# Mixture of experts on tokens sorted by expert through memory, inside a two-pass macaron block

**Profile.** One profiled execution on the slowest core, in us unless ns is written; L12 is line 12 of the kernel. 1 busy time (PEld: TensorE's weight loads), 2 busy tenths in 40 slices (PEclk: granted clock), 3 DMA queues, 4 the chain that ended last, 5 costly groups with the idle time before them and its releaser, 6 DMA issues. The chain is left out here.

```text
span 1525.0 us, 29830 instructions
## 1 busy us (share of the span) xinstructions
PE 1321.7 (87%) x9664; PEld 969.9 (64%) x9664; DVE 1143.9 (75%) x2756; ACT 813.2 (53%) x1897; POOL 834.1 (55%) x1215
## 2 busy tenths in 40 slices
PE   2798999986999997889988895599999996999998
PEld 1466666654777776767766674356666664777776
DVE  4577778743888885999999985457868862788886
ACT  0154555552555555777777773135545553455555
POOL 3365666643677773443344433346656643677775
PEclk9788999996999998999999998559979997899999
DMA  5222322210000000000000000213222220000000
GB/s 180 57 49 45 79 60 58 60 30 1 0 1 1 0 1 0 1 1 1 0 0 0 0 2 1 55 42 72 61 58 58 60 58 2 1 8 14 7 14 14
DMA packets 38837, 44.01 MB, mean 29 GB/s; under 512 B 2432, under 2 KB 33344, under 8 KB 38464
## 3 DMA queue, kind: packets, MB, share of 16 engines
q1 hardware_dynamic: 38720, 42.53, 12.6%
HBM read 5.82 MB, written 2.10 MB: 5 GB/s over the span
## 5 line engine op out<-in xcount | busy, mean ns | idle before, releaser
L417 ACT ACTIVATE mla_pr<-mla_st 128x512 f32<-128x512 f32 x384 | 208.4, 595 | 220.8 <-PE mla_st L643 220.5
L858 POOL TENSOR_TENSOR moe_h_lo<-moe_h,moe_h_hi 128x512 fp32r<-128x512 f32 x192 | 258.1, 1357 | 98.9 <-ACT moe_h_hi L882 97.5
L532 DVE TENSOR_REDUCE mla_mx<-mla_mxp 128x2 f32<-128x512 f32 (+1 forms) x384 | 246.7, 683 | 77.2 <-PE mla_mxp L667 69.8
L384 POOL TENSOR_SCALAR_AFFINE_SELECT mla_pr<-mla_pr 128x256 f32<-128x256 f32 (+1 forms) x384 | 183.8, 491 | 190.8 <-ACT mla_pr L417 180.3
L882 ACT ACTIVATE moe_h_hi<-moe_h 128x512 fp32r<-128x512 f32 x256 | 161.6, 631 | 184.4 <-DVE moe_h L972 182.0
L972 DVE TENSOR_SCALAR moe_h<-moe_hp,weights 128x512 f32<-128x512 f32 x192 | 142.1, 746 | 54.6 <-PE moe_hp L1009 54.1
L655 PE MATMUL mla_mxp<-neg,ident_bf 128*128 128x256 bf16 (+1 forms) x384 | 110.3, 344 | 21.0 <-DVE mla_mx L532 18.4
L1273 ACT ACTIVATE mqa_pr<-mqa_s,mqa_nmax 128x256 f32<-128x256 f32 x256 | 118.3, 471 | 13.0 <-DVE mqa_nmax L1354 11.8
L667 PE MATMUL mla_mxp<-stack 60*128 60x256 f32 (+1 forms) x1024 | 117.6, 332 | 0.0
L1363 DVE TENSOR_SCALAR mqa_pr<-mqa_pr,mqa_recs 128x256 f32<-128x256 f32 x256 | 112.0, 478 | 4.5
L667 PEld LDWEIGHTS mla_mxp<-stack 60*128 60x128 f32 x1024 | 79.8, 206 | 55.3 <-issue 48.5
(11 more groups left out here) (154 smaller groups left out, 3026.2 us busy)
## 6 DMA issues: line engine op xcount, KB each, us to landing
stack<-mla_parts SPq DMA_DIRECT2D x128, 256.0 KB, 4.1
out<-X SPq DMA_DIRECT2D x8, 256.0 KB, 2.3
U<-in_w SPq DMA_DIRECT2D x1, 1024.0 KB, 10.6
mla_w_raw<-in_w SPq DMA_DIRECT2D x1, 1024.0 KB, 7.0
weights<-in_weights SPq DMA_DIRECT2D x1, 877.5 KB, 8.6
X<-in_x SPq DMA_DIRECT2D x1, 512.0 KB, 3.8
stack<-mla_mt_hi SPq DMA_DIRECT2D x32, 16.0 KB
stack<-mla_mt_lo SPq DMA_DIRECT2D x32, 16.0 KB
```

Source lines behind the costliest of these rows:

```text
L384: ins = pool.affine_select(out=view, in_=view, compare_op=ALU.is_ge, fill=0.0, base=0, pattern=[[0, heads], [1, P]], channel_multiplier=-1)
L417: act.activation(pr[:, 2 * v + half, :], st[half][:, :], ACT.Exp, scale=MSCALE)\
L532: dve.tensor_reduce(mx[b % 2][:, t, half * HH + h:half * HH + h + heads], heads_of(mxp[half], v), AX.X, ALU.max, negate=True).then_inc(S.m ...
L858: pool.tensor_tensor(h_lo[r][:, :], h[r][:, :], h_hi[r][:, :].bitcast(F32), ALU.subtract)\
```

**Old kernel.**

| | before |
|---|---|
| median of 3 runs | 1534.91 us (1520.65 to 1540.52) |
| profiled execution / its span | 1526.78 us / 1525.0 us |
| PE busy | 1321.7 us (87%) |
| DVE busy | 1143.9 us (75%) |
| POOL busy | 834.1 us (55%) |
| ACT busy | 813.2 us (53%) |
| DMA moved | 44.01 MB |

**Reference program.**

```python
def moe(x, gate_w, gate_b, W1, b1, W2, b2):
    logits = x @ gate_w.T + gate_b
    top = jnp.argmax(logits, axis=-1)
    onehot = jax.nn.one_hot(top, N_EXPERTS, dtype=x.dtype)          # 4 experts
    h = jax.nn.relu(jnp.einsum('btd,ehd->bteh', x, W1) + b1)        # 128 -> 512
    y = jnp.einsum('bteh,edh->bted', h, W2) + b2                    # 512 -> 128
    return jnp.einsum('bted,bte->btd', y, onehot)
# in _L0_ffn_ref:
x = x + mla_attention(rmsnorm(x, norm1_w), ...)
x = x + moe(rmsnorm(x, norm2_w), gate_w, gate_b, W1, b1, W2, b2)
# whole:
x = x + 0.5 * _L0_ffn_ref(_layernorm(x), ...)
x = x + _L0_attn_ref(_layernorm(x), ...)
x = x + 0.5 * _L0_ffn_ref(_layernorm(x), ...)
```

**Change tried.** The gate, the choice of the expert and each token's place among the tokens of its expert are computed in the mla stage, per sequence. GpSimd scatters each token as a row (normalised input, residual, token number) to a sorted array in memory, with one region of 4096 rows per expert. The moe stage makes a table of 11 chunks of 512 rows, one expert each; for every chunk it loads rows and that expert's weights, computes in float32 without splitting, and scatters the result by token number to memory. The mqa stage loads X from there. The splitting of weights, the one-hot sums and the tiles U and w hi/lo are gone. Ahead of the first scatter, SP fills the first 512 rows of each region of both arrays with rows whose token numbers lie out of bounds.

In the mla stage (VectorE, TensorE and GpSimd parts, cut):

```diff
+FIRST_STEP, LAST_STEP = -4, NB + 3
+            def scatter_rows(b):
+                ...
+                for k in range(KT):
+                    pool.indirect_dma_start(out=T.sorted_rows[base // NB][:, :],
+                                            out_offset=bass.IndirectOffsetOnAxis(ap=pos[b % 2][:, k:k + 1], axis=0),
+                                            in_=rows[b % 2][:, k, :], in_offset=None).then_inc(S.sorted[b % 2], 16)
...
+            def squares(b):        # ACT: 2 Square with row sums
+            def norm_sums(b):      # ACT: 2 scaled copies into rows
+            def residual(b):       # DVE: 0.5 U + X into rows
+            def choose(b):         # DVE: 7 small operations on [128, 2, 4]
+            def place(b):          # DVE: 5 small operations on [128, 2, 4]
...
+                elif kind == "gate_t":
+                    pe.wait_ge(S.xn, n(b))
+                    for k in range(KT):
+                        ins = pe.transpose(bank[:, k * P:(k + 1) * P], rows[b % 2][:, k, ROW_X:ROW_X + D], T.ident[:, :])
+                elif kind == "gate":
+                    ...
+                        ins = pe.matmul(bank[:, k * NE:(k + 1) * NE], xgT[:, k * P:(k + 1) * P], T.gate[:, :], ...)
+                elif kind == "rank":
+                    pe.wait_ge(S.pick, n(b) * PICK)
+                    ...
```

The new moe stage:

```diff
+        @block.sync
+            sp.wait_ge(S.table, (phase + 1) * TABLE)
+            for c in range(CHUNKS):
+                buf = c % 2
+                r = sp.value_load(table[0:1, 0, c:c + 1], ...)
+                e = sp.value_load(table[0:1, 1, c:c + 1], ...)
+                if c >= 2:
+                    sp.wait_ge(S.stored, written(c - 2))
+                    sp.wait_ge(S.xt_ready[buf], nb(c - 2))
+                    sp.wait_ge(S.out, n(c - 2))
+                sp.dma_start(rows[buf][:, :, :], T.sorted_rows[phase][bass.ds(r, CN), :]...).then_inc(S.rows[buf], 16)
+                if c >= 2:
+                    sp.wait_ge(S.h_used[HC - 1], n(c - 2))
+                    sp.wait_ge(S.h[HC - 1], n(c - 2))
+                sp.dma_start(w[buf][:, :], T.experts[bass.ds(e, P), :]).then_inc(S.w[buf], 16)
...
+        @block.gpsimd
+            for c in range(CHUNKS):
+                pool.wait_ge(S.out, n(c))
+                if c:
+                    pool.wait_ge(S.stored, written(c - 1))
+                for k in range(CT):
+                    pool.indirect_dma_start(out=dst, ..., in_=o[buf][:, k, :], ...).then_inc(S.stored, 16)
...
+            def finish(c):         # DVE, after hidden(c + 1, 0)
+                dve.wait_ge(S.h_used[HC - 1], n(c))
+                dve.tensor_tensor(yb[:, :, :], yp[buf]..., b2, ALU.add).then_inc(S.biased, 1)
+                ...
+                dve.scalar_tensor_tensor(o[buf][:, :, :], yb[:, :, :], 0.5, rows[buf][:, :, ROW_R:ROW_R + D],
+                                         op0=ALU.mult, op1=ALU.add).then_inc(S.out, 1)
...
+        @block.tensor
+            def turn_input(c):
+                pe.wait_ge(S.rows[buf], nb(c) * 16)
+                ...                # 4 transposes
+            def block_in(c, q):    # 1 product, 512 columns
+            def block_out(c, q):   # 4 products, 128 columns
+            turn_input(0)
+            for c in range(CHUNKS):
+                block_in(c, 0)
+                block_in(c, 1)
+                block_in(c, 2)
+                block_out(c, 0)
+                block_in(c, 3)
+                block_out(c, 1)
+                if c + 1 < CHUNKS:
+                    turn_input(c + 1)
+                block_out(c, 2)
+                block_out(c, 3)
```

More of the change, by code:

```diff
@@ L71 @@
 X_FIRST = 4
-SLICES = 4
+CT = 4
+CN = CT * P
+CHUNKS = (NB * SEQ + NE * (CN - 1)) // CN
+REGION = NB * SEQ
+ROW_X, ROW_R, ROW_ID, ROW_W = 0, D, 2 * D, 2 * D + 8
+W_IN, W_OUT, W_B2, W_B1 = 0, HID, 2 * HID, 2 * HID + D
+W_WIDTH = 2 * HID + D + HC
 class LoadSems:
@@ L174 @@
 UN_RING = 6
+PICK = 6
+PLACE = 4
 ROW = 8
@@ L224, in __init__ @@
         self.recip = sem("mla_recip")
+        self.squares = sem("mla_squares")
+        self.cleared = sem("mla_cleared")
+        self.g_veps = sem("mla_g_veps")
+        self.g_rnorm = sem("mla_g_rnorm")
+        self.xn = sem("mla_xn")
+        self.residual = sem("mla_residual")
+        self.ids = sem("mla_ids")
+        self.pick = sem("mla_pick")
+        self.place = sem("mla_place")
+        self.sorted = [sem(f"mla_sorted{n}") for n in range(2)]
 def mla_phase(nc, T, S, base, L=None, A=None):
@@ L263, in mla_phase @@
         onT = sb("onT", [D, SEQ])
-        if L:
-            T.w2_raw = sb("w2_raw", [P, NQ * D])
+        U = [sb(f"U{n}", [P, SEQ]) for n in range(2)]
+        rows = [sb(f"rows{n}", [P, KT, ROW_W]) for n in range(2)]
+        square = sb("square", [P, KT, D])
+        ss = sb("ss", [P, KT])
+        g_veps = sb("g_veps", [P, KT])
+        g_rs = sb("g_rs", [P, KT])
+        xgT = sb("xgT", [D, SEQ])
+        lg = sb("lg", [P, KT, NE])
+        top = sb("top", [P, KT])
+        eq = sb("eq", [P, KT, NE])
+        order = sb("order", [P, KT, NE])
+        leading = sb("leading", [P, KT])
+        onehot = sb("onehot", [P, KT, NE], BF16)
+        spot = sb("spot", [P, KT, NE])
+        own = sb("own", [P, KT, NE])
+        posf = sb("posf", [P, KT])
+        pos = [sb(f"pos{n}", [P, KT], U32) for n in range(2)]
         va = T.va
@@ L334, in _ @@
             if L:
-                sp.dma_start(T.w2_raw[:, :], A["w2"]).then_inc(L.w2, 16)
+                sp.wait_ge(L.spare, 1)
+                for region in range(NE):
+                    for dst in T.sorted_rows:
+                        at = region * REGION
+                        sp.dma_start(dst[at:at + CN, :].rearrange("(p k) w -> p k w", k=CT), T.spare[:, :, :])\
+                            .then_inc(L.spare_rows, 16)
             for i in steps:
@@ L393, in _ @@
                         lower(i + 2, 1)
+                    if s == 3 and ok(i - 2):
+                        gate_factors(i - 2)
+                    if s == 4 and ok(i - 2):
+                        number_rows(i - 2)
+                    if s == 5 and ok(i - 3):
+                        scatter_rows(i - 3)
                     if s == 2 and ok(i + 3):
@@ L430, in take_products @@
                 act.activation(ot[:, g, :], ov[:, 0:SEQ], ACT.Copy).then_inc(S.ov_taken[g], 1)
+            def squares(b):
+                act.wait_ge(S.taken["wo"], n(b))
+                act.wait_ge(S.g_veps, n(b - 1))
+                for k in range(KT):
+                    ins = act.activation(square[:, k, :], U[b % 2][:, k * D:(k + 1) * D], ACT.Square,
+                                         accum_out=ss[:, k:k + 1])
+                ins.then_inc(S.squares, 1)
+            def norm_sums(b):
+                act.wait_ge(S.g_rnorm, n(b))
+                if ok(b - 2):
+                    act.wait_ge(S.sorted[b % 2], scattered(b - 2))
+                for k in range(KT):
+                    ins = act.activation(rows[b % 2][:, k, ROW_X:ROW_X + D], U[b % 2][:, k * D:(k + 1) * D], ACT.Copy,
+                                         scale=g_rs[:, k:k + 1])
+                ins.then_inc(S.xn, 1)
             for i in steps:
                 for s in range(SLOTS):
-                    if L and i in (1, 2) and s < SLICES:
-                        upper_slice(act, T, L, i - 1, s)
                     if s == 0 and ok(i + 2):
                         upper(i + 2, 1)
+                    if s == 2 and ok(i - 2):
+                        squares(i - 2)
+                    if s == 4 and ok(i - 2):
+                        norm_sums(i - 2)
+                    if s == 5 and ok(i - 2):
+                        if L and i == 2:
+                            act.wait_ge(L.rest, 2 * 16)
+                        act.wait_ge(S.turn["gate"], n(i - 3))
+                        copy_out("gate_t", i - 2, xgT[:, :], misc["gate_t"][:, 0:SEQ], scale=T.norm2[:, 0:1])
                     if s == 0 and ok(i - 2):
@@ L546, in add_attention @@
                 ins.then_inc(S.taken["wo"], 1)
+            def residual(b):
+                dve.wait_ge(S.taken["wo"], n(b))
+                if ok(b - 2):
+                    dve.wait_ge(S.sorted[b % 2], scattered(b - 2))
+                dve.scalar_tensor_tensor(rows[b % 2][:, :, ROW_R:ROW_R + D], U[b % 2][:, :].rearrange("p (k d) -> p k d", d=D),
+                                         0.5, X[:, cols(b * SEQ, SEQ)].rearrange("p (k d) -> p k d", d=D),
+                                         op0=ALU.mult, op1=ALU.add).then_inc(S.residual, 1)
@@ new lines, in place @@
+            def place(b):
+                done = (b + base) * PLACE
+                ranks = misc["rank"][:, 0:KT * NE].rearrange("p (k e) -> p k e", e=NE)
+                dve.wait_ge(S.turn["rank"], n(b))
+                dve.wait_ge(S.place, done)
+                dve.tensor_tensor(spot[:, :, :], ranks, T.base[:, :].unsqueeze(1).to_broadcast([P, KT, NE]), ALU.add)\
```

(176 more changed lines are left out.)

395 lines of the change are left out of this document (132 added, 263 removed).

**Forecast.** It took the mixture stage as bound by a ring of waits through two row buffers, and the attention stage by an already busy TensorE: 1535 - 40 + 80 + 10 = 1585 us, range 1455 to 1685, chance 0.60 for slower.

**Outcome.** Slower: a run takes 2.6% more time than it did.

The changed kernel takes 1568.68 us (median of 3 runs, 1563.3 to 1576.91) against 1534.91 us: a ratio of 1.0264, 95% interval 1.0147 to 1.0381. It is slower; the interval leaves open whether by more than 2%. Its profiled execution, the slowest of its three runs, has a span of 1574.8 us, 49.8 us more than the 1525.0 us of before.

The account below looks back on a forecast made before the run.

Parts of the forecast that it names:

- Both halves of the argument: Mixture stages each gain only about 20 us because chunks form a ring of waits; attention stages pay 40 us each.
- 80 us for the attention stages: Two attention stages: added work on busy TensorE plus an extra pipeline step, 40 us a stage.
- 30 us of gain for the mixture stages with the reload: Two mixture stages: about 20 us gained in each, less about 10 for reloading X and filling spare rows.
- a ring: Mixture stage: two row buffers make each chunk's load wait for an earlier scatter, 17.7 us a turn with late weights.
- The scatter: Mixture stage, per chunk: four indirect scatters to memory, taken as 7 us, between 2.3 stored plainly and 9.2 in sequence.
- The load: Mixture stage, per chunk: loading about 540 KB of rows, 4.0 us of a turn.
- transposes and the last eight products: Mixture stage, end of a turn on TensorE: transposes 0.60 us and eight products of 128 columns 1.95 us.
- The 1 us reserved for late weights: Mixture stage: weights that land late add 1 us a turn, from 16.7 to 17.7 us.
- The extra pipeline step: Attention stage: one more pipeline step, about 11 us a stage.
- Gate, ranking and sorting: Attention stage, TensorE already busy 292 of 338 us: they add by estimate 1.8 us to each of 16 batches.
- Reload and filling: Reloading X and filling the spare rows add about 10 us to the whole.

Follow-up runs that it names:

- the turns swapped: Changed kernel with the gate's product placed after the transpose of the maxima in the attention stage: 1564.62 us, 1.0293 of the kernel before.

**Why the prediction was right, and where its terms were off.**

The forecast was 1585 us, slower; 1568.68 us was measured, a ratio of 1.0264 (1.0147 to 1.0381). The kernel is slower because the two attention stages pay 99.9 us, and because two row buffers hold the mixture stage at 18.15 us a chunk where 8.3 us are possible, so that the two mixture stages gain 46.8 us and not some 225. Both halves of the argument held. That the sum came so close is in part luck. The forecast had 80 us for the attention stages and 30 us of gain for the mixture stages with the reload; the first was 20 us too small, the second 17 us, the multi-query stage took 3.3 us less, and the errors cancel in the profiled pair (49.8 us longer, 50 forecast; the medians are 33.8 us apart).

**The mixture stage does not get what its arithmetic would allow.** TensorE needs about 8 us per chunk, but only two row buffers close a ring through closing pass, scatter, load, transposes and products, forecast as 17.7 us a turn. Measured were 18.15 us a turn and 8.5 us of it idle on TensorE. The scatter was taken as 7 us without a row for it, between a bound of 2.3 and one of 9.2 us, and is 7.05: 0.8 us until GpSimd starts, four issues 1.29 us apart, and 2.4 us until the load can be issued. That it came out so well was luck. The load was taken as 4.0 and is 3.7. One term was off: transposes and the last eight products were taken as 2.55 us and take 4.25 (436.70 to 440.95), because behind 8.5 us of idleness TensorE runs at 1.2 GHz; the same sixteen records take 3.3 us there, at a granted clock of 0.51, and 1.8 us at 1.00 with three row buffers. The 1 us reserved for late weights did not occur. That the ring is the cause is shown: with a third row buffer, and nothing else changed in what is loaded, computed and stored, a turn takes 8.3 us, the two mixture stages take 236 instead of 415 us, and the kernel 1401.3 us in one run, against 1526.33 for the kernel before on the same chip. Some 180 us of the gain that the sorting could have brought went into this ring.

The Trainium skill, "DMA: Bandwidth & Descriptors" (Anatomy of one DMA — SWDGE), gives 2.0 us plus bytes over 436 GB/s for a DMA issued from GpSimd. That would make 2.15 us, by estimate, for one 64 KB scatter; the trace agrees with 2.3 us.

**The attention stage pays more than the mixture stage gains.** The two attention stages grew by 43.6 and 56.3 us, 99.9 together, while the mixture stages, the reload of X included, gave 46.8 back. The forecast had 40 us a stage. Its parts were mis-sized:

- The extra pipeline step was taken as 11 us. It is 13.1: from the start of the last U to the next stage 14.0 us (389.62 to 403.63) instead of 0.96 (359.1 to 360.06). Nothing else is left to run beside gate, ranking, placing and the last scatter.
- Gate, ranking and sorting were taken as 1.8 us for each sequence, put on a TensorE that is already busy. From the first U to the last it is 2.4 and 2.7 us a sequence, in steady steps 3.6 us (16.9 to 20.5), and most of that is not work. At the full clock TensorE's work grew by 0.7 us a step (15.79 us busy before, 16.47 with the scatters moved), its waits by 1.5 us (1.1 to 2.6), and the remaining 1.4 us go with the lower granted clock, 0.92 instead of 1.00.
- The term that failed is thus this 1.8 us, as work of TensorE. What showed in its place is program order: on GpSimd two scatters, 2.4 us together, stood ahead of the scale factors of the next input; VectorE normalised that input late; and its transpose shared a PSUM bank with the gate's logits. With the scatters alone moved behind the scale factors, a sequence takes 17.8 and 17.7 us instead of 19.1 and 19.3 (16.7 before), and the kernel 1538.34 us, 1.0113 (1.0036 to 1.019) of the kernel before.

The rest of the added step was not taken away. Giving the input transpose another bank, without moving the scatters, cut its wait from 2.5 to 1.3 us and left the steady step at 20.3 us and the sequence at 18.8. Both edits together moved the wait to the query product, at 18.5 and 18.6 us a sequence; moving the choice of the expert behind U removed that wait too, at 18.1 and 18.5 us and 1546.9 us in all. None of them was better than the later scatters alone. How much of the last 1.0 to 1.1 us a sequence is unavoidable work and how much is order stays open.

**Reload and filling, taken as 10 us,** cost about 8 to 9 for the reload: from the last scatter's end at 603.82 to the next stage's first operation 9.6 us pass, landing included. Filling the spare rows cost nothing visible: GpSimd stood idle for only 0.28 us ahead of its first scatter. The first U came at 103.4 us instead of 108.6, but that is no gain of the change: with three row buffers and the same start it came at 107.8, and the step from 65.70 us on ran at a granted clock of 0.52 in the kernel before, the step from 67.19 us at 1.00 in the changed one.

**What to carry to other kernels.**

Before counting the arithmetic that a change removes, follow one buffer through its whole turn, from load to the event that allows the next load: with two buffers here, latencies alone made 18 us out of 8 us of work, and a third buffer was worth some 170 us of the kernel. Work put into a stage that is already full costs by where it stands in each engine's order: ask which operation of the next step lies behind it. A wait taken away there may come back behind the next engine's order, so look at the waits again after every edit, not at the one that was removed.

**What the runs showed of the hardware.**

The length of one wait did not tell TensorE's clock. With the turns swapped, a wait of 1.3 us a step came with a granted clock of 0.90 (20.3 us a step); with the scatters moved, a wait of 1.2 us came with 1.00 over three steps (55.6 us) and with 0.91 in others. The kernel before, with waits of 0.7 us, held 1.00 over four steps and had 0.76 in the step just ahead of them (1130.22 to 1151.78 us). So half of a wait can be removed with next to no gain: 20.5 to 20.3 us.

Small VectorE operations became slow beside GpSimd. With the scatters moved, the comparison of logits with their maximum (L663, 128x8, both inputs in SBUF) took 0.67 us instead of 0.17 and ended 0.1 us after a GpSimd operation that had started just before it:

```profile
1173.77 0.73 POOL L416 TENSOR_TENSOR mla_parts<-mla_rot,mla_parts 128x256 fp32r<-128x256 f32 x1
...
1173.93 0.67 DVE L663 TENSOR_TENSOR mla_eq<-mla_lg,mla_top 128x8 f32<-128x8 f32 x1
```

The median of L663 rose from 0.167 to 0.666 us between the two orders. With turns swapped and scatters moved, a cast of 128x8 to bf16 took 1.44 us in nine steps where 0.17 is usual, and ended within 0.1 us of a run of causal masks on GpSimd. The Trainium skill, "SBUF — State Buffer" (Who interferes with whom), says that a VectorE operation with two SBUF inputs contends with a GpSimd operation that reads SBUF, that a cast in a two-port mode contends with GpSimd too, and that the one that issues second is fully blocked; the two rows agree for the comparison, and no row shows in which mode the cast ran. So moving GpSimd's work in time also moves which VectorE operations it slows; how much of the gain of the later scatters that took back was not measured.
